# Fill projections of an attention stage: full 128-row matmuls, one bank after the other, in place of pairs of 64-row matmuls

**Trace summary.** One profiled execution on the slowest core, in us unless ns is written; L12 is line 12 of the kernel. 1 busy time (PEld: TensorE's weight loads), 2 busy tenths in 40 slices (PEclk: granted clock), 3 DMA queues, 4 the chain that ended last, 5 costly groups with the idle time before them and its releaser, 6 DMA issues.

```text
span 2496.5 us, 45614 instructions; the slowest of 8 cores (2479.8 to 2496.5 us)
## 1 busy us (share of the span) xinstructions
PE 2221.9 (89%) x15192; PEld 1072.8 (43%) x15192; DVE 1182.2 (47%) x1762; ACT 1426.5 (57%) x1800; POOL 647.2 (26%) x524
## 2 busy tenths in 40 slices
PE   2799999989977989899997999999989698979998
PEld 1354444544433434344443454444434243434443
DVE  5455556654435652333433555556534575223343
ACT  5388888878743543222211888888898464312321
POOL 2344344443222211311233111212111121131231
PEclk9999999999998999999998999999999899999999
DMA  9411223345656653211294112121146575121132
GB/s 233 101 42 42 48 52 86 82 110 115 161 107 173 186 115 46 72 43 47 63 172 112 27 39 48 36 52 27 32 122 195 152 181 111 34 69 41 52 85 76
DMA packets 226878, 223.81 MB, mean 90 GB/s; under 512 B 157153, under 2 KB 175073, under 8 KB 226402
## 3 DMA queue, kind: packets, MB, share of 16 engines
q1 hardware_dynamic: 212594, 186.81, 29.2%
q0 software_dynamic: 13584, 33.57, 8.0%
q10 hardware_dynamic: 480, 0.53, 0.1%
HBM read 130.89 MB, written 50.09 MB: 72 GB/s over the span
## 4 chain that ended last, share of the span: by engine, by line
PE 75%; DVE 6%; DMA 5%; issue 5%; SPq 3%; ACT 3%; POOL 2%; DVEq 0%; ACTq 0%; POOLq 0%
PE ps L384 75%; SPq L946 1%; DMA R<-x 1%; ACT R L1030 1%; DMA D<-D 1%; DMA R<-WQK 1%; POOL R L492 1%; POOL R L493 1%; DVE R L1283 1%; SPq L708 1%; DVE nst_b L397 1%; SPq L729 1%; DVE ps L1259 1%; DVE nst_b L398 1%; ACT WQK L419 1%
## 5 line engine op out<-in xcount | busy, mean ns | idle before, releaser
L384 PE MATMUL ps<-R 64*128 64x512 bf16 (+2 forms) x9368 | 1645.1, 378 | 142.3 <-ACT R L1091 21.5
L1030 ACT ACTIVATE R<-ps 128x1024 bf16<-128x1024 f32 x1024 | 1018.9, 1024 | 240.4 <-PE ps L384 220.4
L384 PEld LDWEIGHTS ps<-R 64*128 64x128 bf16 (+2 forms) x9368 | 684.4, 96 | 957.1 <-issue 510.0
L384 PE MATMUL ps<-R,WQK 64*128 64x512 bf16 (+1 forms) x2112 | 375.0, 383 | 18.3 <-DVE R L1157 9.0
L384 PE MATMUL ps<-WVO,R 64*128 64x256 bf16 (+3 forms) x2488 | 287.2, 303 | 72.8 <-DMA R<-R 48.4
L1203 DVE RECIPROCAL D<-D 128x512 f32<-128x512 f32 x64 | 214.4, 3350 | 193.5 <-DMA D<-D 193.5
L409 ACT ACTIVATE nst_m<-nst_m,sm 128x1 f32<-128x1 f32 x128 | 37.4, 292 | 422.7 <-DVE nst_m L403 422.7
L384 PE MATMUL ps<-R,D 128*128 128x512 bf16 x1024 | 237.4, 386 | 32.1 <-DMA D<-D 21.4
L492 POOL TENSOR_TENSOR R<-R 128x512 bf16<-128x512 f32 x64 | 92.0, 1437 | 620.3 <-DVE R L1157 617.0
L384 PEld LDWEIGHTS ps<-WVO,R 64*128 64x128 bf16 (+1 forms) x2488 | 161.7, 96 | 169.3 <-issue 90.6
L1091 ACT ACTIVATE R<-ps 128x512 bf16<-128x512 f32 x128 | 76.2, 596 | 212.0 <-PE ps L384 142.7
(11 more groups left out here) (111 smaller groups left out, 1309.9 us busy)
## 6 DMA issues: line engine op xcount, KB each, us to landing
R<-x SPq DMA_DIRECT2D x54, 512.0 KB, 4.8
R<-R SPq DMA_DIRECT2D x512, 32.0 KB, 1.9
D<-D SPq DMA_DIRECT2D x128, 128.0 KB, 2.3
xscr<-R SPq DMA_DIRECT2D x32, 512.0 KB, 3.3
R<-xscr SPq DMA_DIRECT2D x24, 512.0 KB, 4.6
out<-R SPq DMA_DIRECT2D x24, 512.0 KB, 3.3
WQK<-x SPq DMA_DIRECT2D x10, 512.0 KB, 3.8
x1scr<-WQK SPq DMA_DIRECT2D x10, 512.0 KB, 4.1
```

The source lines that it names most:

```text
L384: return t.matmul(out, lhsT, rhs, start=start, stop=stop, skip_group_check=True, **kw)
L1030: sc.activation(out=P(n * 16 + kt), in_=PS[kt % 2][:, :], func=AF.Exp, scale=0.125).then_inc(ex.sem, ex.up((seq, n, kt)))
```

**Old kernel.**

- time, median of 3: 2503.14 us (2497.98 to 2504.85)
- profiled execution: 2498.01 us
- its span on the slowest core: 2496.5 us
- TensorE busy: 2221.9 us (89%)
- ScalarE busy: 1426.5 us (57%)
- VectorE busy: 1182.2 us (47%)
- GpSimd busy: 647.2 us (26%)
- chain that ended last: TensorE 75%, VectorE 6%, DMA 5%, issue 5%, ScalarE 3%

**Task.**

```python
x = x + attn_a(layernorm(x), w_q, w_k, w_v, w_o)      # 16 heads of 64
x = x + ffn(layernorm(x), ...)                        # 1024 -> 1024
x = x + attn_b(layernorm(x), Wqkv, Wproj, gamma, ...) # one head
x = x + ffn(layernorm(x), ...)

# attn_a
q, k, v = x @ w_q.T, x @ w_k.T, x @ w_v.T             # (s, 16, 64) each
q, k = rope(q), rope(k)
att = softmax(einsum('bqhd,bkhd->bhqk', q, k) / 8)
y = einsum('bhqk,bkhd->bqhd', att, v) @ w_o.T
```

**Change tried.**

`unit_pair` issued, for each piece, one matmul on rows 0 to 63 and one on rows 64 to 127, into two banks. It now issues one matmul over all 128 rows into one bank: the first 8 pieces of a unit fill the first bank, the last 8 the second. The semaphore between the halves is gone. Which pieces are issued where in `ORDER`, the banks, the evictions and everything else stay as they were.

```diff
-        unh = sig("unit_half")
...
             half, c = p // 8, p % 8
             if p == 0:
                 unit_waits(t, seq, i)
-            if half and c == 0:
-                t.wait_ge(unh.sem, unh.at((seq, i)))
-            for rows, k in ((LO, half), (HI, 1 - half)):
-                w, x = unit_ops(seq, i, k, c, rows)
-                r = mm(t, bank(banks[k])[:, 0:cols], w, x, p == 0, half == 1 and c == 7,
-                       tile_position=(rows.start, 0))
-            if p == 7:
-                r.then_inc(unh.sem, unh.up((seq, i)))
+            w, x = unit_ops(seq, i, half, c, ALLR)
+            r = mm(t, bank(banks[half])[:, 0:cols], w, x, c == 0, c == 7)
             if p == 15:
                 r.then_inc(un.sem, un.up((seq, i)))
```

**Forecast.** The prediction took TensorE to bound stage A. Changes of shape costing 169 us, less what existing waits take up, left about 150 us on the path, giving 2650 us, with a range of 2535 to 2800 us.

**Outcome.** The edit cost 7.2% of the run time.

| | before | after |
|---|---|---|
| time, median of 4 | 2503.3 us (lowest 2497.98) | 2686.31 us (lowest 2678.13) |
| ratio, 95% interval | | 1.0724 (1.069 to 1.0759) |
| profiled span, slowest core | 2496.5 us | 2681.5 us |
| instructions in it | 45614 | 41555 |

The kernel became slower, by 183 us between the medians and by 7.2% (181 us) in the ratio. One execution of after, at 2897.45 us, was a disturbed one and is left out of the ratio, though not of the median.

A forecast was written before the change was run, and what follows sets the result against it.

The forecast's parts named there:

- TensorE, not ScalarE, is the tighter engine in this stage: Stage A: a key tile takes 1.18 us, its exponential 1.02 us; ScalarE waits 38.9 us for TensorE in 300 us.
- No streaming time goes: Stage A matmuls: 64-row pairs already start 0.21 us apart per 512 columns, and a full matmul takes as long.
- Half the instructions of a piece go: Pieces in stage A: half of their instructions go; a few us at most were expected from it.
- About 5 us of half waits go: Wait between a unit's halves: about 14 units in "two" steps gain 0.35 us each, 5 us together.
- 1,882 changes of shape: TensorE changes between two 64-row tiles and one 128-row tile at both ends of 941 runs of pieces: 1,882 changes.
- 0.09 us each, 169 us: Each change of shape exposes half of a pair record's 0.18 us tail, 0.09 us, making 169 us in all.
- Some 20 us are taken up by waits that were there anyhow: Some of the 169 us falls where TensorE would have waited anyhow, so about 150 us remain on the path.

**Why the prediction was right.**

**Main cause of the outcome.** In the attention stages with 16 heads, TensorE changes between two 64-row tiles (score and value pairs) and one 128-row tile (the pieces of projections) at both ends of each run of pieces, and each change opens 0.107 us. 1,881 such changes on one core took 200.9 us by the trace, and the kernel lost 183 us. With every matmul of the stage turned full, and so with no change left (half of the scores left out), it took 0.9954 of the time before; with the pieces as lone 64-row tiles, also with none left (half of each sum left out), 1.005 of it. With the pieces gathered in 8 runs a step in place of 15, so with 16 changes and not 30, the changes took 1.66 us a step and not 3.17.

- **TensorE, not ScalarE, is the tighter engine in this stage.** Right. A step of 16 key tiles (48 of the 64 are of this common kind) grew by 3.19 us, the changes in it cost 3.17 us, and ScalarE's wait for TensorE grew over the span from 220.4 to 375.5 us.
- **No streaming time goes.** Right. Neighbours of one shape start 0.216 us apart for 512 columns, as pairs and as full matmuls alike (0.213 us of streaming at 2.4 GHz and 0.002 to 0.003), and the kernel with full matmuls alone had steps of 18.01 us against 18.20.
- **Half the instructions of a piece go.** Right, and worth nothing that the runs show: the kernel with lone 64-row tiles issues as few and had most steps at 18.1 to 18.4 us, before 18.20.
- **About 5 us of half waits go**, those for the semaphore between the two halves of a unit (16 pieces). Right. The one unit issued in one run went from 3.96 to 3.61 us, the 0.35 us of the forecast, and by the order table 14 units have that wait inside a run.
- **1,882 changes of shape.** Right. The trace of one core has 1,886, four of them at the ends of the two stages.
- **0.09 us each, 169 us.** The estimate was half of a record's tail, that is of the 0.18 us by which the record of a matmul outlasts the start of the next. It was too small: most changes cost 0.098 to 0.112 us, in both directions, 201 us in all. That half of the tail came near is luck: it was a guess and not a mechanism. The records show the weight load no longer running ahead under the matmuls before it. How much of the 0.107 us is the load, whose record lasts 0.096 us, and how much is the array being emptied, no run here separates.
- **Some 20 us are taken up by waits that were there anyhow.** The size is about right, the place is not. As a mean of the cores the changes take 202 us and the two attention stages grew by 179 us, so 23 us are missing. The common steps took up nothing (3.17 us of changes, 3.19 us of growth). On core 7 the changes take 201 us and the stages grew by 172 us, and the 29 us that are missing there can be told apart. About 5 us are the half waits. About 15 us are long waits of TensorE for other engines and DMAs that shrank: gaps of over 0.38 us between its matmuls came to 29 us before and to 14 us after, and most of that is three waits in the last eight steps of the first sequence, 4.2 us for a load of weights and 3.6 and 5.4 us for VectorE, of which two were left, 0.8 and 2.8 us. And 5 us are the clock: around these three waits the granted clock read 0.5 (1.2 GHz) for 3.4, 3.4 and 6.8 us, and 22 slots there streamed at half the rate; after the change it read 1.00 in these eight steps. The last three numbers of such a row are the granted clock, the DMA share and GB/s; before and after, around the longest of the waits:

```profile
700.00:710.00 10.00, 4.66 (x28) 1.85 (x26) 4.13 (x8) 3.45 (x5) 2.11 (x1) 0.72 0.45 138
780.00:790.00 10.00, 7.06 (x45) 2.40 (x42) 4.13 (x8) 5.74 (x8) 0.27 (x1) 1.00 0.45 124
```

So a part of what looked like overlap is TensorE no longer losing its clock. The rest, some 4 us on this core, stays open.

The sum of the forecast was 2650 us and the time 2686.31. Of the 36 us between them 32 are the price of a change, 0.107 in place of 0.09 us over 1,882 changes. Not explained is a small growth outside the two stages: the mean span grew by 190 us, 11 more than the stages. The kernels without changes of shape show 9 us (lone tiles) and 10 us (all full) of such growth as well, so I don't put it down to the change. What was taken up beyond the forecast, some 4 us, goes the other way.

By the Trainium skill, "TensorEngine Tiling (Array Packing)", Key Properties, a change of tiling mode, not of the tile alone, drains TensorE. The trace agrees that only the mode costs: pairs on the tiles at rows 0 and 64 follow each other at 0.216 us with nothing between, and a change from two row tiles to the whole array or back opens 0.107 us; that this gap is a drain, no run here shows. By the Trainium skill, "TensorE: Matmul & The Clock Gate", Step-by-step: what each phase is for, the engine pulls weight loads ahead of matmuls in flight. The trace agrees within one shape, with loads one slot ahead; across a change the load starts under 0.01 us ahead of its matmul.

**What to carry to other kernels.**

Count the changes between tile shapes in the order of instructions, not the matmuls: where TensorE is the bound, each cost 0.10 to 0.11 us here, half a 512-column matmul. If the neighbours must be row tiles, as the scores of 64-wide heads are here, a product over 128 rows can be written as two half-row tiles into two banks at the same rate, and it then pays for one wait between its halves, 0.33 us, only where they stand next to each other. Where all neighbours are full as well, full matmuls lose nothing (18.01 us a step against 18.20, in a kernel that leaves out half of the scores). A busy share does not show this loss, since it was 89% before and 90% after; start-to-start distances do.

**What the runs showed that I had not expected.**

- The price is the same both ways, within 0.01 us: a median of 0.099 to 0.110 us into the full shape and 0.098 to 0.109 us back.
- It hides almost nowhere. I had thought that changes next to existing waits would be taken up by them, yet in a common step 30 changes cost 3.17 us and the step grew by 3.19.
- A matmul that waits for the one directly before it, by a semaphore on the same engine, starts 0.33 us past the end of the streaming. That is three changes of shape, and an order with 8 runs of pieces a step in place of 15 took 2723.81 us against 2686.31, although it has 14 changes a step fewer: it has 11 of these waits a step between halves of a value product and not 6. In part that comes of the runs, and in part of a shift by one half of all value products, which the new order brought with it.
- The slower kernel lost less to the clock. In the last eight steps of the first attention stage TensorE waited three times for 3.6 to 5.4 us before, the granted clock read 0.5 around these waits, and 22 slots ran at half the rate; after, it had two waits of 0.8 and 2.8 us and no such slot.
